# Products of split operands on TensorE, in another order

**Profiler page.** The page is one execution under the profiler, slowest core; times in us unless marked ns, Lnnn a source line. Parts: engine busy times, 40 slices in busy tenths (PEclk is TensorE's granted clock), DMA queues, the critical chain, the costliest instruction groups (busy, mean ns, idle before and its releaser), DMA issues.

```text
span 497.4 us, 8896 instructions
## 1 busy us (share of the span) xinstructions
PE 482.1 (97%) x2998; PEld 429.8 (86%) x2998; DVE 384.2 (77%) x979; ACT 297.7 (60%) x701; POOL 277.5 (56%) x370
## 2 busy tenths in 40 slices
PE   9999999999999999999999999999999999999983
PEld 7788888999888888889999999999999989899972
DVE  2767876785766498988888788888888895667897
ACT  2366246337555667756776676776775766655663
POOL 1344344224575556487786686776786796422344
PEclk9999999999999999999999999999999999999997
DMA  9912000020131103765656656655656656000002
GB/s 283 363 44 86 0 1 1 0 76 11 53 98 51 35 0 92 211 183 157 199 159 168 186 149 172 184 159 164 190 148 174 183 149 161 1 1 0 2 1 84
DMA packets 55628, 54.47 MB, mean 110 GB/s; under 512 B 3744, under 2 KB 50464, under 8 KB 55584
## 3 DMA queue, kind: packets, MB, share of 16 engines
q1 hardware_dynamic: 54496, 52.86, 36.6%
q10 hardware_dynamic: 1088, 1.05, 0.6%
HBM read 34.37 MB, written 19.53 MB: 108 GB/s over the span
## 4 chain that ended last, share of the span: by engine, by line
PE 70%; DVE 11%; DMA 6%; ACT 4%; POOL 3%; issue 3%; SPq 1%; ACTq 0%; DVEq 0%; POOLq 0%
PE bank L452 18%; PE bank L453 18%; PE bank L454 18%; PE bank L751 3%; PE bank L753 3%; PE bank L752 3%; DMA MV<-turned_dram 2%; DMA turned_dram<-BT 2%; PE bank L685 2%; PE bank L684 2%; PE bank L765 1%; ACT E L969 1%; PE bank L697 1%; PE bank L695 1%; PE bank L581 1%
## 5 line engine op out<-in xcount | busy, mean ns | idle before, releaser
L1278 POOL TENSOR_TENSOR PT_lo<-MV,PT_hi 128x512 fp32r<-128x512 f32 (+1 forms) x96 | 84.9, 920 | 49.7 <-ACT PT_hi L1072 49.7
L1061 ACT ACTIVATE PR<-SM,nmax 128x128 f32<-128x128 f32 (+3 forms) x128 | 72.0, 562 | 56.6 <-DVE nmax L1648 55.3
L1220 POOL TENSOR_TENSOR E_lo<-E,E_hi 128x512 fp32r<-128x512 f32 x24 | 31.0, 1297 | 54.5 <-ACT E_hi L974 46.8
L1648 DVE CUSTOM_DVE_ANT_0 SM<-bank,causal 128x384 f32<-128x384 f32 (+3 forms) x102 | 54.0, 530 | 7.9 <-PE bank L753 6.3
L452 PE MATMUL bank<-XT_hi,W_hi 128*128 128x512 f32 x128 | 52.5, 410 | 0.3 <-DVE XT_lo L1366 0.2
L454 PE MATMUL bank<-XT_hi,W_lo 128*128 128x512 f32 x128 | 50.5, 394 | 0.0
L453 PE MATMUL bank<-XT_lo,W_hi 128*128 128x512 f32 x128 | 50.4, 394 | 0.0
L1667 DVE STREAM_TRANSPOSE BT<-PR 128x128 f32<-128x128 f32 (+1 forms) x100 | 46.1, 491 | 3.5 <-POOL PR L1262 2.3
L1072 ACT CAST PT_hi<-MV 128x512 fp32r<-128x512 f32 (+1 forms) x100 | 40.5, 454 | 13.8 <-DMA MV<-turned_dram 13.6
L969 ACT ACTIVATE E<-bank,nmax 128x512 f32<-128x512 f32 x24 | 16.5, 688 | 41.8 <-DVE nmax L1436 41.7
L454 PE MATMUL bank<-PT_hi,V_lo 128*128 128x128 f32 (+3 forms) x130 | 41.5, 319 | 0.0
(11 more groups left out here) (197 smaller groups left out, 1605.7 us busy)
## 6 DMA issues: line engine op xcount, KB each, us to landing
MV<-turned_dram SPq DMA_DIRECT2D x100, 160.0 KB, 3.2
turned_dram<-BT SPq DMA_DIRECT2D x25, 384.0 KB, 2.9
stage<-pack SPq DMA_DIRECT2D x32, 256.0 KB, 3.8
turned_dram<-BT SPq DMA_DIRECT2D x25, 256.0 KB, 3.3
ln_dram<-Wq_sb SPq DMA_DIRECT2D x4, 512.0 KB, 2.6
Wk_sb<-ln_dram SPq DMA_DIRECT2D x16, 128.0 KB, 2.9
X<-x SPq DMA_DIRECT2D x2, 512.0 KB, 8.5
wraw<-wupT SPq DMA_DIRECT2D x1, 1024.0 KB, 10.4
```

The costliest lines, as they stand in the source:

```text
L1061: act.activation(PR[:, c, 0:(c + 1) * P], SM[:, c % 2, 0:(c + 1) * P], ACT.Exp, bias=nmax1[:, c:c + 1], scale=-1.0, accum_out=sum1[:, c:c ...
L1220: pool.tensor_tensor(E0_lo[:, m, :], E0[:, m, :], E0_hi[:, m, :], ALU.subtract).then_inc(e0_lo, 1)
L1278: pool.tensor_tensor(by_quad(PT_lo[w % 2], c), moved_part(w, c), by_quad(PT_hi[w % 2], c), ALU.subtract).then_inc(mv_lo, 1)
L1648: dve.tensor_tensor_reduce(SM[:, c % 2, 0:n], s_bank(w, c)[:, 0:n], mask, 1.0, HIGHEST, ALU.add, ALU.min, nmax1[:, c:c + 1]).then_inc(s_ma ...
```

**Timings so far.**

| | before |
|---|---|
| median of 3 runs | 502.12 us |
| profiled execution, its own time | 499.2 us |
| its span | 497.4 us |
| TensorE matmuls (PE) busy | 482.1 us (97%), 2998 matmuls |
| TensorE weight loads (PEld) busy | 429.8 us (86%), 2998 loads |
| VectorE (DVE) busy | 384.2 us (77%) |
| ScalarE (ACT) busy | 297.7 us (60%) |
| GpSimd (POOL) busy | 277.5 us (56%) |
| granted TensorE clock | full up to 450 us, 0.94 on average from there to the end |

**Reference program.**

```python
# block 0: 3 heads of width 256, no mask; FFN with ternary weights, 256 -> 1024 -> 256
attn0 = mean_h( softmax(Q0 K0^T / 16) V0 );  x = x + attn0(ln(x)) @ fc_w.T + fc_b
x = x + (silu(ln(x) @ wu.T) * (ln(x) @ wg.T)) @ wd.T
# block 1: 16 heads of width 128, causal; then an int8 product
q = einsum('bpd,hde->bphe', x, W_Q) + b_Q          # k, v alike
attn = softmax(where(causal, einsum('bqhe,bkhe->bhqk', q, k) / sqrt(128), -1e5))
z = einsum('bkhe,bhqk->bqhe', v, attn)
x = x + einsum('bqhe,hed->bqd', z, W_O) + b_O
x = x + int8_product(ln(x))
```

**Patch.** Two helpers stand beside `split_mm`. `high_mm` issues the two matmuls with the high part of the operand that is made last, `high_mm_out` does so where that operand is the stationary one. In seven products the loop over the pieces runs twice: first all matmuls with the high part, behind a wait for it, then all with the low part, behind a wait for that. `scores` and the value projections stay as they were. The number of matmuls is the same. The diff, cut to its core (`project_y`, `scores0`, `down`, `attend_half` and `project_last` are changed in the same manner):

```diff
+        def high_mm(pe, dst, a_hi, a_lo, b_hi, first, share=False):
+            pe.matmul(dst, a_hi, b_hi, start=first, stop=False, skip_group_check=share)
+            return pe.matmul(dst, a_lo, b_hi, start=False, stop=False, skip_group_check=share)
...
             def attend0(s):
-                    pe.wait_ge(e0_lo, CT * s + m + 1)
+                    pe.wait_ge(e0_hi, CT * s + m + 1)
                     pe.wait_ge(pj0_done, v_use(s, m) + 1)
...
+                    pe.wait_ge(e0_lo, CT * s + m + 1)
+                    for c in range(CT):
+                        mm = pe.matmul(bank[6 + c // 2][:, (c % 2) * D:(c % 2 + 1) * D],
+                                       E0_lo[:, m, c * P:(c + 1) * P], V0_hi[:, m, :], start=False,
+                                       stop=(h == H0 - 1 and m == CT - 1), skip_group_check=True)
...
             def up_gate(q):
                 if e == 0:
-                    pe.wait_ge(xt_lo, 4 + 2 * (b + 1))
+                    pe.wait_ge(xt_hi, 4 + 2 * (b + 1))
...
             def project_qk(w, which):
                 for k in range(KD):
-                    mm = split_mm(pe, bank[(3 * w + which) % 2][:], W_hi[p % 2][:, which, k, cols],
-                                  W_lo[p % 2][:, which, k, cols], XT_hi[:, k, half_cols(b)],
-                                  XT_lo[:, k, half_cols(b)], k == 0, k == KD - 1)
+                    high_mm(pe, bank[(3 * w + which) % 2][:], W_hi[p % 2][:, which, k, cols],
+                            W_lo[p % 2][:, which, k, cols], XT_hi[:, k, half_cols(b)], k == 0)
+                if w == 0 and which == 0:
+                    pe.wait_ge(xt_lo, 10)
+                for k in range(KD):
+                    mm = pe.matmul(bank[(3 * w + which) % 2][:], W_hi[p % 2][:, which, k, cols],
+                                   XT_lo[:, k, half_cols(b)], start=False, stop=(k == KD - 1))
...
             def attend(w):
                 if by_dma(w):
-                    pe.wait_ge(mv_lo, CT * moved_windows(w + 1))
+                    pe.wait_ge(mv_hi, CT * moved_windows(w + 1))
+                elif w > 0:
+                    pe.wait_ge(pt_hi, turns(w + 1))
                 else:
                     pe.wait_ge(t_free, turns(w + 1))
...
                 for j in range(CT):
-                    q0 = j * P
                     v = (slice(None), CT * (g % V_GROUPS) + j, slice(h * DH, (h + 1) * DH))
-                    mm = split_mm(pe, bank[6][:, q0:SEQ], V_hi[v], V_lo[v], PT_hi[w % 2][:, j, q0:SEQ],
-                                  PT_lo[w % 2][:, j, q0:SEQ],
-                                  j == 0, j == CT - 1, share=True)
+                    high_mm(pe, bank[6][:, j * P:SEQ], V_hi[v], V_lo[v], PT_hi[w % 2][:, j, j * P:SEQ], j == 0,
+                            share=True)
+                if by_dma(w):
+                    pe.wait_ge(mv_lo, CT * moved_windows(w + 1))
+                else:
+                    pe.wait_ge(t_free, turns(w + 1))
+                for j in range(CT):
+                    v = (slice(None), CT * (g % V_GROUPS) + j, slice(h * DH, (h + 1) * DH))
+                    mm = pe.matmul(bank[6][:, j * P:SEQ], V_hi[v], PT_lo[w % 2][:, j, j * P:SEQ], start=False,
+                                   stop=(j == CT - 1), skip_group_check=True)
...
             def project_out(g, r):
-                    pe.wait_ge(z_free, 2 * g + 3)
+                    pe.wait_ge(z_hi, 2 * g + 2)
...
                     for h in range(2):
-                        mm = split_mm(pe, out_bank(g, r)[:, i * D:(i + 1) * D], Z_hi[g % 2][:, h, cols], Z_lo[g % 2][:, h, cols],
-                                      WO_hi[p % 2][:, h, :], WO_lo[p % 2][:, h, :], h == 0, h == 1)
+                        for wo in (WO_hi, WO_lo):
+                            pe.matmul(out_bank(g, r)[:, i * D:(i + 1) * D], Z_hi[g % 2][:, h, cols], wo[p % 2][:, h, :],
+                                      start=(i == 0 and h == 0 and wo is WO_hi), stop=False, skip_group_check=True)
+                if r == 0:
+                    pe.wait_ge(z_free, 2 * g + 3)
...
```

More of the change, by code:

```diff
@@ L454, in split_mm, with high_mm_out @@
             return pe.matmul(dst, a_lo, b_hi, start=False, stop=last, skip_group_check=share)
+        def high_mm(pe, dst, a_hi, a_lo, b_hi, first, share=False):
+            pe.matmul(dst, a_hi, b_hi, start=first, stop=False, skip_group_check=share)
+            return pe.matmul(dst, a_lo, b_hi, start=False, stop=False, skip_group_check=share)
+        def high_mm_out(pe, dst, z, w_hi, w_lo, first):
+            pe.matmul(dst, z, w_hi, start=first, stop=False, skip_group_check=True)
+            pe.matmul(dst, z, w_lo, start=False, stop=False, skip_group_check=True)
         def half_cols(b, c=0, n=CT):
@@ L600, in project_y @@
                 b, h = divmod(s, H0)
-                pe.wait_ge(xt_lo, 2 * (b + 1))
+                pe.wait_ge(xt_hi, 2 * (b + 1))
                 for j in range(KD):
@@ L605, in project_y @@
                     for k in range(KD):
-                        mm = split_mm(pe, pj0_bank(use)[:], GF_hi[:, h, k, j * P:(j + 1) * P],
-                                      GF_lo[:, h, k, j * P:(j + 1) * P], XT_hi[:, k, half_cols(b)],
-                                      XT_lo[:, k, half_cols(b)], k == 0, k == KD - 1)
+                        high_mm(pe, pj0_bank(use)[:], GF_hi[:, h, k, j * P:(j + 1) * P],
+                                GF_lo[:, h, k, j * P:(j + 1) * P], XT_hi[:, k, half_cols(b)], k == 0)
+                    pe.wait_ge(xt_lo, 2 * (b + 1))
+                    for k in range(KD):
+                        mm = pe.matmul(pj0_bank(use)[:], GF_hi[:, h, k, j * P:(j + 1) * P],
+                                       XT_lo[:, k, half_cols(b)], start=False, stop=(k == KD - 1))
                     mm.then_inc(pj0_psum, 1)
@@ L618, in scores0 @@
                     pe.wait_ge(xt_lo, 4)
+                if m == 0:
+                    pe.wait_ge(pj0_hi, y_use(s, KD - 1) + 1)
                 for k in range(KD):
-                    mm = split_mm(pe, bank[i % 3][:], XT_hi[:, k, half_cols(b, m, 1)], XT_lo[:, k, half_cols(b, m, 1)],
-                                  Y_hi[:, k, :], Y_lo[:, k, :], k == 0, k == KD - 1)
+                    high_mm(pe, bank[i % 3][:], XT_hi[:, k, half_cols(b, m, 1)], XT_lo[:, k, half_cols(b, m, 1)],
+                            Y_hi[:, k, :], k == 0)
+                if m == 0:
+                    pe.wait_ge(pj0_done, y_use(s, KD - 1) + 1)
+                for k in range(KD):
+                    mm = pe.matmul(bank[i % 3][:], XT_hi[:, k, half_cols(b, m, 1)], Y_lo[:, k, :], start=False,
+                                   stop=(k == KD - 1))
                 mm.then_inc(s0_psum, 1)
@@ L639, in attend0 @@
                 for m in range(CT):
-                    pe.wait_ge(e0_lo, CT * s + m + 1)
+                    pe.wait_ge(e0_hi, CT * s + m + 1)
                     pe.wait_ge(pj0_done, v_use(s, m) + 1)
                     for c in range(CT):
[L643 to L646, removed]
+                        dst = bank[6 + c // 2][:, (c % 2) * D:(c % 2 + 1) * D]
+                        pe.matmul(dst, E0_hi[:, m, c * P:(c + 1) * P], V0_hi[:, m, :],
+                                  start=(h == 0 and m == 0 and c % 2 == 0), stop=False, skip_group_check=True)
+                        pe.matmul(dst, E0_hi[:, m, c * P:(c + 1) * P], V0_lo[:, m, :], start=False, stop=False,
+                                  skip_group_check=True)
+                    pe.wait_ge(e0_lo, CT * s + m + 1)
[3 more added lines that the diff above has]
+                                       stop=(h == H0 - 1 and m == CT - 1), skip_group_check=True)
                 if h == H0 - 1:
@@ L655, in _ @@
                     values0(0, 1)
-                pe.wait_ge(pj0_done, y_use(s, KD - 1) + 1)
                 for m in range(CT):
@@ L682, in up_gate @@
                     for k in range(KD):
-                        w = weights[:, k, e * P:(e + 1) * P]
-                        pe.matmul(dst, w, XT_hi[:, k, half_cols(b)], start=(k == 0), stop=False)
-                        mm = pe.matmul(dst, w, XT_lo[:, k, half_cols(b)], start=False, stop=(k == KD - 1))
+                        pe.matmul(dst, weights[:, k, e * P:(e + 1) * P], XT_hi[:, k, half_cols(b)], start=(k == 0),
+                                  stop=False)
+                    if e == 0:
+                        pe.wait_ge(xt_lo, 4 + 2 * (b + 1))
+                    for k in range(KD):
+                        mm = pe.matmul(dst, weights[:, k, e * P:(e + 1) * P], XT_lo[:, k, half_cols(b)], start=False,
+                                       stop=(k == KD - 1))
                     mm.then_inc(signal, 1)
@@ L689, in down @@
                 b, e = divmod(q, ECH)
-                pe.wait_ge(hid_lo, q + 1)
+                pe.wait_ge(hid_hi, q + 1)
                 if e == 0:
@@ L693, in down @@
                 for c in range(CT):
```

(54 more changed lines are left out.)

**Outcome.** Change in run time: -0.64%.

The changed kernel takes 498.01 us (median of 10 runs, 496.32 to 500.75), the kernel before, timed beside it, 501.43 us (10 runs, 499.26 to 504.81). The ratio is 0.9936, with a 95% interval of 0.9914 to 0.9959: 3.2 us faster, 2.1 to 4.3 us by the interval (the two medians by themselves lie 3.4 us apart).

The account below looks back on a forecast made before the run. The prediction took TensorE to bound the kernel, busy 482.1 of 497.4 us. Its terms, -1.8 for waits, -1.0 for pace and +0.6 for added waits, made -2.2 us: 499.8 us, range 496.5 to 503.0.

Parts of the forecast that it names:

- 1.1 us for PT_lo: TensorE's wait for the low part of the turned probabilities, listed once at 1.1 us as idle time to win.
- the starts of the two blocks: Waits for low parts where blocks 0 and 1 begin: XT_lo 0.3 us, and 0.2 us listed at block 1.
- the 1.0 us of pace: Parting three 128-column matmuls ending each of 31 attention products spares about 0.055 us each, 1.7 at most, 1.0 counted.
- the 0.6 us for added waits: About a hundred added waits on TensorE, mostly satisfied long before, at about 0.01 us each: 0.5 to 1 us lost.
- Waits named in the prediction: TensorE's idle time ended by low parts, about 3 us in all, of which 1.8 us was taken as won.
- Z_lo at the end: Two waits of 0.4 us each, to be covered by four or more high products of 0.12 us each.
- XT_lo at the start: TensorE's wait for the low part of XT at the first projection of Y, listed at 0.3 us.

**Why the time fell by 3.2 us and not quite for the reasons given.**

The prediction was 499.8 us, with a range of 496.5 to 503.0, from a sum of 2.2 us won on the 502.12 us of three runs (which is 499.9). The measured median is 498.01 us against 501.43 us of the kernel before beside it; the ratio makes that 3.2 us won (2.1 to 4.3). The direction and the mechanism were right: TensorE starts products while the low parts of their operands are still being made. Most terms of the sum were not, and that the total came near is partly luck. Of the waits that it listed, the longest, 1.1 us for PT_lo, gave nothing; the starts of the two blocks gave 1.34 us where 0.5 us was listed; the 1.0 us of pace did not come, and the 0.6 us for added waits was not lost.

**The main cause, shown.** At the start of block 0, at the start of block 1 and at the end TensorE stood waiting for a low part, and at none of the three did the next wait take the gain back. Measured on rows of VectorE, the stretch at each place became shorter by 0.76, 0.58 and 0.66 us, 2.0 us together. A second trace of the changed kernel shows the same within 0.03 us, and so does every other kernel where the place was changed (at the start of block 1 only together with the down product). A kernel with these places and the down product alone took 498.83 us against 501.60 before (0.9960, 0.9931 to 0.9990: 0.5 to 3.5 us won). With the new order but all waits for low parts put back ahead of their products, nothing was won (0.9994, 0.9967 to 1.0021).

**Waits named in the prediction: 1.8 us to win.** It listed PT_lo 1.1, Z_lo 0.8 and XT_lo 0.3 us and a few small ones, about 3 us, and took 1.8 of them as won. Z_lo at the end was right, 0.66 won of 0.8. XT_lo at the start was undersized: idle time of 0.3 us was listed, and the stretch became 0.76 us shorter. The rows of TensorE there, before and then after, show it:

```profile
17.84 0.50 PE L452 MATMUL bank<-XT_hi,GF_hi 128*128 128x512 f32 x1 [0.27 <-DVE XT_lo L1371]
18.17 0.39 PE L453 MATMUL bank<-XT_lo,GF_hi 128*128 128x512 f32 x1
...
22.02 0.28 PE L454 MATMUL bank<-GF_hi,XT_lo 128*128 128x256 f32 x1
22.29 0.50 PE L452 MATMUL bank<-Y_hi,XT_hi 128*128 128x512 f32 x1
22.62 0.39 PE L453 MATMUL bank<-Y_lo,XT_hi 128*128 128x512 f32 x1
```

```profile
17.06 0.58 PE L458 MATMUL bank<-XT_hi,GF_hi 128*128 128x512 f32 x1
...
21.36 0.28 PE L454 MATMUL bank<-GF_hi,XT_lo 128*128 128x256 f32 x1
21.48 0.39 PE L458 MATMUL bank<-Y_hi,XT_hi 128*128 128x512 f32 x1
```

Here the wait cost more than its idle figure: the records of matmuls overlap and run past the start of the next, which hides part of the wait, and the first matmul behind the wait takes 0.33 us to the next start, where 0.23 is the pace. The later rows show a wait ahead of the scores, for the low part of Y, that the list of waits does not hold at all: before, the 256-column matmul ahead of them takes 0.27 us to the next start, after, 0.12. At the start of block 1 the list had 0.2 us; 0.58 came, and only because the down product behind it was parted too. Without that, the early projection met the wait for the low part of HID, and the stretch stayed at 7.12 us (7.25 before, 6.67 after).

**PT_lo, the largest of them, was not won.** The wait was there as listed, in the second window that is turned by DMA, and it went away, but it was not the end of its chain. These are ScalarE's rows, before and after, in which it takes up the turned probabilities of the next window:

```profile
219.03 1.03 ACT L1072 CAST PT_hi<-MV 128x512 fp32r<-128x512 f32 x2 [1.56 <-DMA MV<-turned_dram]
219.97 0.68 ACT L1055 ACTIVATE Q_hi<-bank,bias 128x512 fp32r<-128x512 f32 x1
```

```profile
219.09 1.03 ACT L1132 CAST PT_hi<-MV 128x512 fp32r<-128x512 f32 x2 [3.10 <-DMA MV<-turned_dram]
220.03 0.68 ACT L1115 ACTIVATE Q_hi<-bank,bias 128x512 fp32r<-128x512 f32 x1
```

And TensorE's in the changed kernel:

```profile
213.15 0.86 PE L825 MATMUL bank<-PT_lo,V_hi 128*128 128x512 f32 x4 [0.25 <-DVE PT_lo L1733]
...
221.64 0.36 PE L452 MATMUL bank<-W_hi,XT_hi 128*128 128x256 f32 x1 [1.37 <-DVE Q_lo L1693]
```

The DMA delivers at the same time in both, so that the cast starts at 219.03 and 219.09 us, though the second Q_lo, early in the block, came 1.2 us sooner in the changed kernel; ScalarE waits 3.10 instead of 1.56 us for it, Q_hi stands behind that cast in ScalarE's order, Q_lo behind Q_hi, and TensorE waits 1.37 us for Q_lo. The chain of waits of the changed kernel shows the store and the load that it hangs on (start, us, what):

```profile
207.96 6.00 DMA turned_dram<-BT
...
215.30 3.77 DMA MV<-turned_dram
```

With the attention product alone changed, the wait for PT_lo went and one of 1.48 us for Q_lo came, and the kernel took 500.20 us (0.9995, 0.9974 to 1.0016). All ten traces agree: in the four whose attention product starts without its low part, TensorE waits 1.4 to 2.5 us for Q_lo there, and in the six others 0.9 to 1.95 us for PT_lo and at most 0.7 us for Q_lo. That the transfer sets the time was not tested by changing the transfer.

The moved wait can cost more than itself. In the second trace of the changed kernel TensorE stood 1.9 us for Q_lo, and the granted clock of the stretch behind that wait is 0.50, the lower of its two levels, 1.2 GHz. The columns are start:end of the stretch, its length, busy time and instructions of PE, PEld, DVE, ACT and POOL, granted clock, DMA share and GB/s:

```profile
221.30:224.60 3.30, 3.30 (x14) 3.20 (x15) 2.93 (x10) 2.61 (x6) 2.87 (x7) 0.50 0.68 165
```

From the projection behind the wait to the third matmul of the attention product it took 3.49 us there, and 2.12 us at the full clock in the first trace: 1.4 us lost. The clock fell so behind a wait for Q_lo in three of the four traces with such an attention product (stands of 1.8 to 2.5 us), and nowhere in the windows of the six others, where one stand of 1.95 us for PT_lo left it full. One trace each does not tell how often it happens in the timed executions.

**The pace: 1.0 us to win.** The prediction held that parting the three 128-column matmuls at the end of an attention product spares one gap of 0.055 us each time. It does not: the 256-column matmul behind the product still takes 0.17 us, and an undisturbed window takes 9.306 us instead of 9.294, 0.3 us lost over 24 windows. This step failed. The gap only moved. The two short matmuls that still stand together are followed by a 512-column one, which starts at 308.65 us; the one behind it starts at 308.94:

```profile
308.94 0.51 PE L825 MATMUL bank<-PT_lo,V_hi 128*128 128x384 f32 x3
```

That is 0.29 us where 0.23 is the pace. So three matmuls, each right behind a short one, still take about 0.055 us more than the pace of their columns: a short one, this one and the 256-column one, where before it was two short ones and the 256-column one. With the new order and all waits put back ahead of their products a window is as slow (9.307 us), so the added waits have no part in it; with the attention product alone put back it is 9.293 us again.

**The added waits: 0.6 us lost, by the prediction.** The runs show no such cost in the windows of block 1: with the waits added or not, an undisturbed window is the same to 0.001 us.

So 2.0 us at three places, less 0.3 us of pace, are shown. The 3.2 us, and 3.0 us when the changed kernel was measured again, leave 1.3 to 1.5 us that are not placed; with the lower ends of the intervals, 2.1 and 1.9 us, it would be 0.2 to 0.4. All products but those at the three places, changed alone, took 1.0009 (0.9978 to 1.0040) of the time before, so they win nothing measurable by themselves. Yet with everything changed but the attention product of block 1, all three stretches were short and the kernel still took 0.9982 (0.9958 to 1.0005) of the time before, some 2 us more than the whole change, and the intervals hardly overlap. By the times, the attention product may add to the gain in the company of the others, which its traces, with a slower window and a moved wait, do not explain. Whether it does, or the rest is scatter of the executions, stays open.

The page "TensorE: Matmul & The Clock Gate" of the Trainium skill says, in its section "Step-by-step: what each phase is for", that matmuls stay in program order and only weight loads are pulled ahead. The trace agrees: ahead of the attention product that waited for PT_lo before, no matmul starts between 212.54 and 213.87 us, and the steps behind it come after it.

**What to carry to other kernels.**

Parting a product so that its first half needs only what is ready early wins time only where the wait that goes away was the last of its chain; follow the chain one step on, through the transfers and the in-order engine that takes them up, before counting a wait as won. Where waits stand close in a row, part all of them, or the next one takes the gain. On a pipelined engine size a wait by the distance of starts against the pace, not by the idle time in a list.

**What the runs showed of the hardware that was not expected.**

A wait of 0.27 us listed ahead of a matmul came with a first matmul that took 0.33 us to the next start in place of 0.23.

Behind a stand of 1.9 us TensorE's granted clock was 0.50 (1.2 GHz) from 221.3 to 224.6 us in one trace; behind one of 1.95 us, in another kernel, it stayed full.

The store of the turned probabilities took 6.00 us from issue to landing at the start of the windows in the changed kernel, against medians of 2.9 and 3.3 us over all stores of this kind (of two sizes). In the kernel before, the same store was issued 1.2 us later and took 5.03 us: of the head start 0.2 us was left at its landing, and nothing at the end of the load behind it. The page "DMA: Bandwidth & Descriptors" of the Trainium skill, section "Latency and other measured facts", gives the latency of an access to HBM, the device memory, as 0.2 us on average and 2 us at high load; the trace shows the DMA engines 0.9 busy or more in 6 of the 8 slices of 0.475 us behind that issue, which agrees in direction; no run here parts latency from queueing.

With equal matmuls and equal loads, an undisturbed window of block 1 took 9.307 us in one order of the attention product and 9.293 us in the other, the same in each of the kernels that had that order.
